# Expert results gathered while the tiles still run, and their weighted sum taken by TensorE

## The diff under test

`results` is gathered into twelve batches of buffers: seven of their own, and five that lie over `x` and `xT`, which are no longer needed once the blocks run. DVE works out, for each group of four batches, how many stores must have landed for all its blocks to be in DRAM; POOL waits for that count and gathers the group while the loop goes on. The last four batches are gathered after the loop, each when a buffer is free. The weighted sum becomes six accumulating products on PE with 128x128 matrices that hold the weights on their diagonal, which ACT writes, and DVE adds the result to `acc`. The linear attention of the second layer now clears `results` with 16 stores of zeros. The final loops are unrolled.

```diff
+            def clear(b, i):
+                sp.wait_ge(s_zeros, 1)
+                sp.dma_start(results[bass.ds(b * CLEAR * P, CLEAR * P), :].rearrange("(p a) d -> p (a d)", p=P), zeros[:]).then_inc(s_cleared, 16)
+
             def load_again(b, i):
                 wait(sp, s_ys, b - 1)
                 sp.dma_start(xr[:, i, :], tokens(x_in, b)).then_inc(s_xr[i], 16)

-            pipeline(sp, [(0, load), (2, load_again)])
+            pipeline(sp, [(0, load), (2, load_again), (2, clear)])
+            sp.wait_ge(s_cleared, 16 * B)
...
+            nc.gpsimd.memset(zeros[:], 0.0).then_inc(s_zeros, 1)
...
-        acc, xT, x = ph.sb("acc", [P, B, D]), ph.sb("xT", [P, KC, B * S]), ph.sb("x", [P, B, D])
+        acc, wide = ph.sb("acc", [P, B, D]), ph.sb("wide", [P, 2 * B * D])
+        x, xT = wide[:, 0:B * D].rearrange("p (b d) -> p b d", b=B), wide[:, B * D:].rearrange("p (c t) -> p c t", c=KC)
...
-        got, wcol = ph.sb("got", [P, DEEP, TOP_K, D]), ph.sb("wcol", [P, DEEP, 8])
-        sums, xo = ph.sb("sums", [P, DEEP, D]), ph.sb("xo", [P, DEEP, D])
+        OWN, OVER = 7, 5
+        SLOTS_OF_ROWS = OWN + OVER
+        own = ph.sb("got", [P, OWN, TOP_K, D])
+        over = wide[:, 0:OVER * TOP_K * D].rearrange("p (n k d) -> p n k d", n=OVER, k=TOP_K)
+        got = [own[:, n, :, :] for n in range(OWN)] + [over[:, n, :, :] for n in range(OVER)]
+        diag = ph.sb("diag", [P, 2, TOP_K, P])
+        sums, xo = ph.sb("sums", [P, 2, D]), ph.sb("xo", [P, DEEP, D])
+        known, known_f = ph.sb("known", [P, NG], U32), ph.sb("known_f", [P, 1])
...
+            pool.wait_ge(s_known, NG)
+
+            def gather(b):
+                n = b % SLOTS_OF_ROWS
+                wait(pool, s_mixed, b - SLOTS_OF_ROWS + 1)
+                take_waits(NG + b)
+                for k in range(TOP_K):
+                    pool.indirect_dma_start(got[n][:, k, :], None, results,
+                                            bass.IndirectOffsetOnAxis(ap=place[:, b, k:k + 1], axis=0)).then_inc(s_got[n], 16)
+
+            for b in range(SLOTS_OF_ROWS):
+                if b % GB == 0:
+                    stored = pool.value_load(known[0:1, b // GB:b // GB + 1], min_val=16, max_val=16 * NT // RING)
+                    for i in range(RING // 2):
+                        pool.wait_ge(s_kept[i], stored)
+                gather(b)
             for i in range(RING // 2):
                 pool.wait_ge(s_kept[i], 16 * NT // RING)
-
-            def gather(b):
-                wait(pool, s_sum, TOP_K * (b - DEEP + 1))
-                take_waits(NG + b)
-                for k in range(TOP_K):
-                    pool.indirect_dma_start(got[:, b % DEEP, k, :], None, results,
-                                            bass.IndirectOffsetOnAxis(ap=place[:, b, k:k + 1], axis=0)).then_inc(s_got[b % DEEP], 16)
-
-            for t in range(B + 3):
-                if t < B:
-                    gather(t)
-                if t >= 3:
-                    ln.power(pool, t - 3)
+            for b in range(B):
+                ln.power(pool, b)
+                if b + SLOTS_OF_ROWS < B:
+                    gather(b + SLOTS_OF_ROWS)
...
+            pe.wait_ge(s_yg, NT)
+
+            for b in range(B):
+                n = b % SLOTS_OF_ROWS
+                pe.wait_ge(s_got[n], 16 * TOP_K * (b // SLOTS_OF_ROWS + 1))
+                pe.wait_ge(s_diag, b + 1)
+                wait(pe, s_sum, b - 1)
+                for k in range(TOP_K):
+                    m = nc.tensor.matmul(pD[b % 2][:, 0:D], diag[:, b % 2, k, :], got[n][:, k, :], start=k == 0, stop=k == TOP_K - 1)
+                m.then_inc(s_mixed, 1)
...
-            def store(b, i):
+            act.wait_ge(s_known, NG + 1)
+
+            def weights_on_diagonal(b):
+                wait(act, s_mixed, b - 1)
+                for k in range(TOP_K):
+                    e = nc.scalar.activation(diag[:, b % 2, k, :], ident[:], ACT.Copy, scale=weight[:, b, k:k + 1])
+                e.then_inc(s_diag, 1)
+
+            def store(b):
                 act.wait_ge(ln.s_done, b + 1)
-                act.dma_start(tokens(x_out, b), xo[:, i, :]).then_inc(s_stored[i], 16)
-
-            pipeline(act, [(0, store)], body=DEEP)
+                act.dma_start(x_out[b], xo[:, b % DEEP, :]).then_inc(s_stored[b % DEEP], 16)
+
+            for t in range(B + 3):
+                if t < B:
+                    weights_on_diagonal(t)
+                if t >= 3:
...
-                step(V.tensor_tensor(expert_sum[:], expert_sum[:], of_tile[:], ALU.add))
+                step(V.tensor_tensor(expert_sum[:], expert_sum[:], of_tile[:], ALU.add),
+                     V.tensor_scalar(known_f[:], end[:, E - 1:E], 1.0 / (P * RING), 0.5 - 0.5 / RING, ALU.mult, ALU.add))
+                step(V.tensor_scalar(known_f[:], known_f[:], MAGIC, None, ALU.add))
+                step(V.tensor_scalar(known_f[:], known_f[:], MAGIC, 16.0, ALU.subtract, ALU.mult))
+                V.tensor_scalar(known[:, q:q + 1], known_f[:], 16.0, 16.0 * NT // RING, ALU.max, ALU.min).then_inc(s_known, 1)
...
-                step(V.tensor_reduce(weight[:, :, k], per_expert(pair[:]), AX.X, ALU.add))
+                last = V.tensor_reduce(weight[:, :, k], per_expert(pair[:]), AX.X, ALU.add)
+                if k < TOP_K - 1:
+                    step(last)
+            last.then_inc(s_known, 1)
...
-            def weigh(b, i):
-                wait(dve, s_sum, TOP_K * (b - DEEP + 1))
-                V.tensor_copy(wcol[:, i, 0:TOP_K], weight[:, bass.ds(b, 1), 0:TOP_K].rearrange("p o k -> p (o k)")).then_inc(s_wcol, 1)
-                dve.wait_ge(s_wcol, b + 1)
-                dve.wait_ge(s_got[i], landed(b, i, TOP_K, DEEP))
-                for k in range(TOP_K):
-                    before_ = acc[:, bass.ds(b, 1), :].rearrange("p o d -> p (o d)") if k == 0 else sums[:, i, :]
-                    wait(dve, s_sum, TOP_K * b + k)
-                    V.scalar_tensor_tensor(sums[:, i, :], got[:, i, k, :], wcol[:, i, k:k + 1], before_, ALU.mult, ALU.add).then_inc(s_sum, 1)
-                dve.wait_ge(s_sum, TOP_K * (b + 1))
-                ln.statistics(dve, sums[:, i, :], b)
-
-            def norm(b, i):
-                wait(dve, s_stored[i], landed(b - DEEP, i, 1, DEEP))
-                ln.result(dve, sums[:, i, :], xo[:, i, :], b)
-
-            pipeline(dve, [(1, norm), (0, weigh)], body=DEEP)
+            def residual(b):
+                dve.wait_ge(s_mixed, b + 1)
+                V.tensor_tensor(sums[:, b % 2, :], pD[b % 2][:, 0:D], acc[:, b, :], ALU.add).then_inc(s_sum, 1)
+                dve.wait_ge(s_sum, b + 1)
+                ln.statistics(dve, sums[:, b % 2, :], b)
+
+            def norm(b):
+                wait(dve, s_stored[b % DEEP], 16 * (b // DEEP))
+                ln.result(dve, sums[:, b % 2, :], xo[:, b % DEEP, :], b)
+
+            for t in range(B + 1):
+                if t > 0:
+                    norm(t - 1)
+                if t < B:
+                    residual(t)
```

More of the change, by code:

```diff
@@ L1314, in linear_attention_1_early, with linear_attention_1 @@
     ]
-def linear_attention_1(nc, x_in, x_out, w, early, prefetch=()):
+def linear_attention_1(nc, x_in, x_out, w, results, early, prefetch=()):
     with ExitStack() as ctx:
@@ L1332, in linear_attention_1 @@
         ms, rms = ph.sb("ms", [P, 1]), ph.sb("rms", [P, 1])
+        zeros, s_zeros, s_cleared = ph.sb("zeros", [P, CLEAR * D]), ph.sem("zeros"), ph.sem("cleared")
         y, xo = ph.sb("y", [P, 2, D]), ph.sb("xo", [P, 2, D])
@@ L2150, in moe_ffn_1 @@
         s_xgt, s_xgT, s_gu, s_gate_t, s_ht, s_dt, s_yg = (ph.sem(n) for n in ("xgt", "xgT", "gu", "gate_t", "ht", "dt", "yg"))
-        s_got, s_wcol, s_sum = ph.sems("got", DEEP), ph.sem("wcol"), ph.sem("sum")
+        s_got, s_known, s_diag, s_mixed, s_sum = ph.sems("got", SLOTS_OF_ROWS), ph.sem("known"), ph.sem("diag"), ph.sem("mixed"), ph.sem("sum")
         block = ctx.enter_context(nc.Block())
@@ L2338, in _ @@
             pipeline(act, [(1, gated), (3, results_out)], n=NT, body=RING)
-            def store(b, i):
-                act.wait_ge(ln.s_done, b + 1)
-                act.dma_start(tokens(x_out, b), xo[:, i, :]).then_inc(s_stored[i], 16)
-            pipeline(act, [(0, store)], body=DEEP)
+            act.wait_ge(s_known, NG + 1)
[5 more added lines that the diff above has]
+            def store(b):
+                act.wait_ge(ln.s_done, b + 1)
+                act.dma_start(x_out[b], xo[:, b % DEEP, :]).then_inc(s_stored[b % DEEP], 16)
[3 more added lines that the diff above has]
+                if t >= 3:
+                    store(t - 3)
             for i in range(DEEP):
@@ L2644, in build @@
         ternary_ffn_0(nc, middle[1], middle[2], w, rows, ternary_0, [linear_1])
-        linear_attention_1(nc, middle[2], middle[3], w, linear_1, [cross_1])
+        linear_attention_1(nc, middle[2], middle[3], w, results, linear_1, [cross_1])
         cross_attention_1(nc, middle[3], middle[4], w, cross_1)
```

## The computation

```python
shared = silu(x @ sg_w.T) * (x @ su_w.T) @ sd_w.T
scores = sigmoid(x @ gate_w.T) + gate_bias          # (2048, 64)
# keep the 4 best of 8 groups of experts, then the 6 best experts of each token
topk_w = topk_w / (topk_w.sum(-1, keepdims=True) + 1e-08)
h = silu(einsum('th,eih->eti', x, eg_w)) * einsum('th,eih->eti', x, eu_w)
routed = einsum('eti,ehi,te->th', h, ed_w, comb)    # comb: the weights, 0 elsewhere
out = layernorm(x + shared + routed)
```

## The kernel as it stood

| what | before |
|---|---|
| median of 3 runs | 2128.73 us (2128.01 to 2141.55) |
| profiled execution | 2127.04 us |
| span of its trace | 2125.2 us, mean granted clock 0.861 |
| PE busy | 1558.5 us (73%) |
| DVE busy | 1216.4 us (57%) |
| POOL busy | 619.0 us (29%) |
| last store of `results` seen by POOL | about 1967 us of the span |

### Its profile

The page is one execution under the profiler, slowest core; times in us unless marked ns, Lnnn a source line. Parts: engine busy times, 40 slices in busy tenths (PEclk is TensorE's granted clock), DMA queues, the critical chain, the costliest instruction groups (busy, mean ns, idle before and its releaser), DMA issues. The chain is left out here.

```text
span 2125.2 us, 44890 instructions
## 1 busy us (share of the span) xinstructions
PE 1558.5 (73%) x15313; PEld 1256.4 (59%) x15313; DVE 1216.4 (57%) x2991; ACT 638.7 (30%) x1537; POOL 619.0 (29%) x586
## 2 busy tenths in 40 slices
PE   3367599999969982756996999999635399999000
PEld 3334267777757771335775999999633299998000
DVE  6955366767636668972554555656375533333244
ACT  1024245454513331544663222222110033333000
POOL 0034021212111113000112666565247500000774
PEclk8579799999989995768998999999757699999555
DMA  1400112222121123652110000000123399999332
GB/s 49 108 29 13 38 46 62 55 58 57 36 80 49 49 85 119 239 190 72 39 37 31 6 14 12 12 12 7 30 92 104 127 388 400 395 394 350 104 109 67
DMA packets 145101, 221.34 MB, mean 104 GB/s; under 512 B 23697, under 2 KB 112370, under 8 KB 141298
## 3 DMA queue, kind: packets, MB, share of 16 engines
q1 hardware_dynamic: 95666, 158.44, 21.8%
q10 hardware_dynamic: 40128, 36.53, 5.1%
q0 software_dynamic: 9216, 25.18, 3.8%
HBM read 152.55 MB, written 67.53 MB: 104 GB/s over the span
## 5 line engine op out<-in xcount | busy, mean ns | idle before, releaser
L1904 POOL TENSOR_TENSOR xa_bands<-xa_band,xa_mine 128x1548 f32<-128x1548 f32 x64 | 202.8, 3203 | 2.2 <-PE xa_pS L1962 2.2
L1962 PEld LDWEIGHTS xa_pS<-xa_kept,xa_bands 128*128 128x128 f32 x1536 | 181.5, 192 | 4.7 <-DVE xa_kept L2053 0.7
L1962 PE MATMUL xa_pS<-xa_kept,xa_bands 128*128 128x128 f32 x1536 | 181.9, 275 | 0.4 <-DVE xa_kept L2053 0.4
L2294 PE MATMUL moe_pU<-moe_xgT,moe_we 128*128 128x128 f32 x1280 | 170.9, 277 | 0.2 <-DMA moe_we<-L_ffn_experts 0.2
L2458 DVE COPY moe_xgT<-moe_pG 128x256 f32<-128x256 f32 x160 | 67.9, 425 | 178.7 <-PE moe_pG L2284 178.7
L2294 PEld LDWEIGHTS moe_pU<-moe_xgT,moe_we 128*128 128x128 f32 x1280 | 157.4, 194 | 0.7 <-DMA moe_we<-L_ffn_experts 0.6
L2014 ACT ACTIVATE xa_prob<-xa_pS,xa_negmax 128x128 f32<-128x128 f32 x256 | 73.2, 369 | 254.0 <-DVE xa_negmax L2062 254.0
L434 POOL TENSOR_TENSOR sa_ks<-sa_g 128x512 f32<-128x512 f32 x32 | 40.0, 1273 | 244.9 <-DVE sa_g L759 244.9
L2328 ACT ACTIVATE moe_g<-moe_pU 128x128 f32<-128x128 f32 x160 | 44.5, 278 | 220.2 <-PE moe_pU L2294 220.2
L2300 PE MATMUL moe_pD<-moe_we,moe_h 128*128 128x256 f32 x320 | 109.7, 425 | 0.3 <-DVE moe_h L2463 0.3
L2204 POOL DMA_INDIRECT rows<-moe_x,moe_place x96 | 94.5, 984 | 29.0 <-issue 29.0
(11 more groups left out here) (526 smaller groups left out, 3987.3 us busy)
## 6 DMA issues: line engine op xcount, KB each, us to landing
moe_we<-L_ffn_experts SPq DMA_DIRECT2D x162, 384.0 KB, 5.1
rows<-ff_zeros SPq DMA_DIRECT2D x16, 1280.0 KB, 5.2
moe_xg<-rows SPq DMA_DIRECT2D x80, 256.0 KB, 4.9
results<-moe_yg ACTq DMA_DIRECT2D x80, 256.0 KB, 5.0
sa_rank<-ranks SPq DMA_DIRECT2D x16, 768.0 KB, 5.1
xa_x<-x SPq DMA_DIRECT2D x32, 128.0 KB, 2.0
x<-xa_xo ACTq DMA_DIRECT2D x32, 128.0 KB, 1.7
rk_x<-x SPq DMA_DIRECT2D x8, 256.0 KB, 2.8
```

Of the source, the lines that this page charges most:

```text
L1904: nc.gpsimd.tensor_tensor(bands[:, g, :, :].rearrange("p a (m r) -> p a m r", r=3), band[:].rearrange("p (m r) -> p m r", r=3).unsqueeze(1 ...
L1962: mm = nc.tensor.matmul(pS[g % 2][:, t * P:(t + 1) * P], bands[:, g, 3 * t + c, 0:P], kept[:, g, t, c:c + S], start=False, stop=t == TILES ...
L2294: m = nc.tensor.matmul(pU[i % 2][:, half * P:(half + 1) * P], we[:, i, c:c + INTER], xgT[:, i % 2, k, :], start=k == 0, stop=k == KC - 1)
```

## On the chip

Change in run time: -2.8%.

The changed kernel takes 2074.43 us (median of 4 runs, 2073.22 to 2080.77) against 2135.14 us for the kernel before in the same comparison (2128.01 to 2141.99). The ratio is 0.9724 with a 95% interval of 0.9687 to 0.9761: 2.8% faster. The trace after spans 2072.2 us, 53.0 us less than the 2125.2 us of the trace before; 0.975 lies inside the interval, near its upper end, because the trace before is one of that kernel's quicker executions.

The account below looks back on a forecast made before the run. After the blocks the kernel was taken to be bound by POOL issuing gathers. The tail's -67 us, the loop's +24 and the clears' +1 sum to -42, so 2087 us, range 2060 to 2112 us.

Parts of the forecast that it names:

- POOL bounds the old tail, DVE's sums hide behind it: Tail after the blocks: 160 us, bound by POOL issuing 96 gathers, 1.27 us each; DVE sums mostly hide or interleave.
- The first four batches of the new tail take 8.5 us each, paced by POOL, 34 us: New tail, first four batches: a power of 0.58 us, a small operation and six gathers each on POOL, 34 us together.
- The other twelve batches take 4 us each, 48 us: New tail, nothing left to gather: PE 2.8 us a batch, about twice that at clock 0.50; taken as 4 us, 48 us.
- 11 us for the start, the last chain and its store: New tail: 11 us for its start, last chain and store, within a tail of 93 us.
- The loop pays 24 us for 9.4 MB at 394 GB/s: Block loop: DMA has hardly room for the early gathers' 9.4 MB, so 24 us at 394 GB/s is charged in full.
- The clears of `results` cost 0 to 3 us, put at 1 us: Clears of `results`, in a stage with little traffic: 0 to 3 us, entered in the sum as +1.
- The strongest way to the other side: weights come late, PE stalls, and its clock falls to 0.50 for 70 blocks: Block loop: small gather packets delay weights; +116 us instead of +24, 2178 us; slower by over 1% given 0.05.

## Review

### Why the prediction was right in sign and within its range, and which term was mis-sized

The prediction was 2087 us with a range of 2060 to 2112 us, faster by over 1%. Measured were 2074.43 us, 2.8% under the kernel before (ratio 0.9724, 0.9687 to 0.9761); the 42 us forecast, 2.0%, were too few. By the traces the tail gave 80.4 us where 67 were forecast, the block loop took back 23.1 where 24 were, and the stages ahead of it took 4.3 where 1 was: 53.0 us in all. The main cause of the outcome is that 72 of the 96 gathers, about 1.27 us of POOL each, run while the block loop keeps the other engines busy, and no longer between the last block and the end: the tail fell from 160.6 to 80.2 us. With the early gathers alone, and the sums still on VectorE, the kernel took 2095.16 us (ratio 0.9815, 0.9783 to 0.9847); with the products alone and all gathers at the end it took 2119.83 us (0.9935, 0.9911 to 0.9959).

- **POOL bounds the old tail, DVE's sums hide behind it.** Right. With the products and nothing else the tail only fell from 160.6 to 150.4 us.
- **The first four batches of the new tail take 8.5 us each, paced by POOL, 34 us.** Right: the powers follow each other after 8.2 us, 32.8 us for the four. With only eight batches of buffers the tail was 103.5 us, 23.3 us longer, since eight batches then go at that pace.
- **The other twelve batches take 4 us each, 48 us.** This is the mis-sized term. Eleven rounds took 28.2 us, 2.57 us each. The time of a batch is that of its twelve matmul records on PE, 0.216 us apart (2.59 us), and I had put 2.8 us for that and then raised it to 4 us for the chain through DVE and POOL and for a low clock. Neither came: the granted clock was 0.94 on average in that stretch, and while PE runs the sum of a batch, DVE and POOL finish the one before it.
- **11 us for the start, the last chain and its store.** Too little: 8.5 us passed until the first power and 10.7 us from the last power to the end. ACT begins with the diagonals only after its last block (1992.5 us), and PE's first sum took 4.5 us, from 1994.5 to 1999.0 us, against 2.59 us later; the granted clock was 0.80 on average from 1992 to 2034 us. Both mis-sizings together make the tail 80 instead of 93 us.
- **The loop pays 24 us for 9.4 MB at 394 GB/s.** Right in size, and in its mechanism for the larger part. The loop grew by 23.1 us. In the 130 us with gathers the core moved 397 GB/s against 395 GB/s before, and the blocks moved 9.3 MB less while the gathers moved 9.4 MB. With a third less weight traffic in the loop the same gathers cost 5.2 instead of 22.4 us, counted in matmul records that are missing; with 48 instead of 72 early gathers the loop grew by 15.3 us; with gathers of half the bytes they cost 15.0 us. So two thirds of the 22.4 us go with the bytes (twice the 7.4 us that half of them saved); what the rest goes with, and the 5.2 us, was not settled.
- **The clears of `results` cost 0 to 3 us, put at 1 us.** Within the bounds, above the 1 us. The linear attention took 199.6 and 198.6 us in the two kernels without clears, from its first load to its last result, and 201.5 to 202.1 us in the five that have them: about 2.6 us. The rest of the 4.3 us is 1.6 us that the kernel after was already behind when that stage began, ahead of every part of the change, and 0.1 us later on.
- **The strongest way to the other side: weights come late, PE stalls, and its clock falls to 0.50 for 70 blocks.** PE did stall, but the clock stayed at 1.00 in every stretch of the loop after 1750 us.

The stalls are in the list of waits of the kernel after, from 1780 to 1910 us (total, number, longest):

```profile
PE moe_pG L2305 <- DMA moe_xg<-rows: 18.4, 18, 1.7
```

They are short, at most 1.7 us, and spread over the stretch. The transfers that PE depends on had become slow: these are the issues in that stretch with the median time to landing at the end of the line, kernel after.

```profile
q1 hardware_dynamic: 18016, 33.69, 68.0%
q0 software_dynamic: 3456, 9.44, 18.6%
...
moe_we<-L_ffn_experts SPq DMA_DIRECT2D x66, 384.0 KB, 11.0
...
moe_xg<-rows SPq DMA_DIRECT2D x33, 256.0 KB, 10.2
moe_got<-results,moe_place POOLq DMA_INDIRECT x42, 5.8
```

The same in the kernel before:

```profile
q1 hardware_dynamic: 21940, 41.17, 82.9%
...
moe_we<-L_ffn_experts SPq DMA_DIRECT2D x78, 384.0 KB, 4.8
...
moe_xg<-rows SPq DMA_DIRECT2D x39, 256.0 KB, 4.7
```

A load of weights landed 4.8 us after its issue in the kernel before and 11.0 us after it with gathers beside it, while a gather needed 5.8 us. The loads of SyncE's queue moved 33.69 instead of 41.17 MB.

### What to carry to other kernels

Work that one engine issues at the end can be moved under a loop even when that loop already fills the DMA: what it then costs is its bytes at the rate of the loop (23 us for 9.4 MB here), which is worth it where issuing it at the end costs more (72 gathers at 1.27 us of POOL). A faster sum gains only for the batches that no slower stage paces: the products were worth 10.2 us alone and 19.9 us on top of the early gathers, so count the rounds that a part really bounds before you price it. For a pipelined chain take the time of its slowest engine in a round, not that plus a margin for the others.

### What the runs showed of the hardware

- The DMA of one core stood at 391 to 402 GB/s in the stretches of the loop from 1750 to 1950 us, in the kernel before and the kernel after, whether gathers were in it or not. The share of the engines' time was 1.05 to 1.06 there; with smaller packets in the loads it was the same 1.05 at only 377 GB/s. The Trainium skill, "DMA: Bandwidth & Descriptors", section "Where 436 GB/s comes from", names 435 GB/s for the fabric and about 358 GB/s for one core's share of the memory; the traces lie between the two.
- PE idled 18.4 us out of 130 us in stalls of up to 1.7 us, and the granted clock stayed at 1.00 (2.4 GHz). In the part of the tail that the gathers pace, where PE was busy for 26.36 of 42 us, it was 0.80 on average, and 0.51 in the tail of the kernel before, where PE had nothing to do.
- In the linear attention ACT issues three loads for the next stage, and issuing them took longer while the first clear was under way. ACT's queue before, and then after:

```profile
961.25 7.73 ACTq L73 DMA_DIRECT2D xa_mine<-kernels  x3
```

```profile
962.83 11.16 ACTq L73 DMA_DIRECT2D xa_mine<-kernels  x3
962.92 0.43 SPq L1356 DMA_DIRECT2D results<-la_zeros  x1
```

The first copy of that stage on ACT waits behind them, so it came 3.4 us later relative to the stage's first load. With the products alone, and so without clears, issuing them took 8.45 us; with the early gathers alone, and so with clears, 10.83 us. This points to the clears, and to the memset of zeros that comes with them; no run parted the two.
